# Early fusion with attention and experts: only batch 0 is prepared ahead of the attention loop

### What does this kernel compute?

```python
x: (4, 3, 224, 224)   txt: (4, 512, 128)
patches = x.reshape(4, 3, 8, 28, 8, 28).transpose(0, 2, 4, 1, 3, 5).reshape(4, 64, 2352)
tokens = concat([class_token, einsum('bpi,hi->bph', patches, W) + b]) * pos_embed      # (4, 65, 128)
h = concat([tokens, txt], axis=1)                                                      # (4, 577, 128)
n = layernorm(h)
q, k, v = n @ Wq, n @ Wk, n @ Wv                       # 8 heads; q and k have 64 columns a head, v 128
s = q k^T / 8;  s = where(s == 0, -1e9, s);  att = softmax(s)
y = (att v) @ Wo + bo + n
h = h + layernorm(y) * gamma + beta
n = layernorm(h);  route each row to the best of 8 experts by softmax(n @ Ws + bs)
out = h + prob_max * (gelu(n @ W1[e] + b1[e]) @ W2[e] + b2[e])
```

### Which lines change?

Ahead of the loop only batch 0 is prepared. Its patches are embedded with the operands swapped: the pixels are the stationary operand and the transposed weights move, so the tokens come out as rows. The pixels of the other batches are loaded later, GpSimd packs them contiguously in four pieces of seven pixel columns, and four fills of the loop embed them; VectorE adds up the pieces, and further fills turn them into rows and transpose the normalised rows of batches 1 to 3. Layer normalisation is done tile by tile with the batch statistics instructions, and no longer with wide reductions and squares on ScalarE. Keys of batch 0 are made in chunks, four of its ten value halves move into the loop, PSUM is named by eight banks, loads have another order and a semaphore each, and the expert weights are loaded once the last piece is embedded.

The core of the diff:

```diff
...
+    S0, S1, S2, S3, PREP, OUT, T0, T1 = range(8)
+    REGION_OF = {("text", 0): S0, ("queries", 0): S1, ("first",): PREP, ("chunk", 0, 0, 0): S2, ("chunk", 0, 1, 0): S3,
+                 ("tail",): OUT, ("chunk", 0, 0, 1): PREP, ("chunk", 0, 1, 1): OUT,
+                 ("chunk", 0, 2, 0): PREP, ("chunk", 0, 2, 1): OUT, ("half", 0, 0, 0): T0, ("half", 0, 1, 0): T1,
+                 ("half", 0, 2, 0): PREP, ("half", 0, 3, 0): OUT, ("half", 0, 4, 0): T0,
+                 ("chunk", 0, 3, 0): PREP, ("chunk", 0, 3, 1): OUT, ("half", 0, 0, 1): T1}
+    FILL_AT = {6: ("embed", 0), 7: ("text", 1), 9: ("embed", 1), 12: ("embed", 2), 15: ("embed", 3), 17: ("tokens",),
+               21: ("tails",), STEPS - 3: ("text", 2), 2 * STEPS - 3: ("text", 3)}
+    for t in range(1, NT):
+        FILL_AT[t] = ("half", 0, t, 1)
+    for n, i in enumerate((10, 13, 18, 22, 26, 28, 30, 33)):
+        FILL_AT[i] = ("chunk", 1, n % NX, n // NX)
+    for n, i in enumerate((11, 14, 19, 20, 23, 25, 27, 29, 31, 34)):
+        FILL_AT[i] = ("half", 1, n // 2, n % 2)
     for b in range(B):
         for t in range(NT):
             at = b * STEPS + t * H
             if b * NT + t + 1 < TILES:
                 FILL_AT[at] = ("queries", b * NT + t + 1)
-            if b + 1 < B:
+            if 0 < b < B - 1:
...
+        XC = V1[0:CI, H * D:H * D + 3 * PX // PIECES * (B - 1) * NPATCH].rearrange("p (n j m) -> p n j m", n=3, j=PX // PIECES)
...
+            load_pixels(0)
+            sp.dma_start(h_row[:, 0:NX, 0:D], txt[0].rearrange("(t p) d -> p t d", p=P)).then_inc(ld_txt[0], 16)
+            sp.dma_start(WqS[:, :], Wq).then_inc(ld_Wq, 16)
+            sp.dma_start(WkS[:, :], Wk).then_inc(ld_Wk, 16)
+            sp.dma_start(WvS[:, :], Wv).then_inc(ld_Wv, 16)
+            sp.dma_start(WoS[:, :, :], Wo.rearrange("(h v) d -> v h d", v=D)).then_inc(ld_Wo, 16)
+
+            def cross_queries(r):
+                sp.wait_ge(q_lo, 2 * (r + 1))
+                sp.dma_start(QX[K:2 * K, r % 2, :, :].bitcast(F32), QS[0:K, r % 2, :, :].bitcast(F32)).then_inc(q_crossed, 16)
+                sp.dma_start(QX[0:K, r % 2, :, :].bitcast(F32), QS[K:2 * K, r % 2, :, :].bitcast(F32)).then_inc(q_crossed, 16)
+
+            def load_text(b):
+                sp.dma_start(h_row[:, b * NT:b * NT + NX, 0:D],
+                             txt[b].rearrange("(t p) d -> p t d", p=P)).then_inc(ld_txt[b], 16)
+
+            cross_queries(0)
+            load_text(1)
+            for b in range(1, B):
+                load_pixels(b)
             for t, v in ((boS, bo), (gammaS, gamma), (betaS, beta), (bsS, bs)):
                 sp.dma_start(t[:, :], v.partition_broadcast(P)).then_inc(ld_small, 16)
             sp.dma_start(WsS[:, :], Ws).then_inc(ld_small, 16)
-
-            sp.wait_ge(pre_fill, 6)
+            load_text(2)
+            load_text(3)
...
+            for r in (1, 2):
+                cross_queries(r)
+                for e in range((r - 1) * E // 2, r * E // 2):
+                    sp.dma_start(by_expert[e * REGION:(e + 1) * REGION, :].rearrange("(t p) c -> p t c", p=P),
+                                 blank[:, :].unsqueeze(1).to_broadcast([P, REGION // P, ROW])).then_inc(ld_blank, 16)
+            cross_queries(3)
+            sp.wait_ge(filled, FILL["embed", PIECES - 1][0] + 1)
...
+            def pack_pixels(piece):
+                if piece == 0:
+                    for b in range(1, B):
+                        pool.wait_ge(ld_pixels[b], 16 * C)
+                if piece >= 3:
+                    pool.wait_ge(filled, FILL["embed", piece - 3][0] + 1)
+                n = PX // PIECES
+                every = X[:, GRID:B * GRID, :].rearrange("p g n -> p (g n)").rearrange("p (m j) -> p j m", j=PX)
+                nc.gpsimd.tensor_copy(XC[:, piece % 3, :, :], every[:, piece * n:(piece + 1) * n, :])\
+                    .then_inc(pixels_packed, 1)
+
+            for piece in range(3):
+                pack_pixels(piece)
+            pool.wait_ge(ld_small, 16 * 5)
             base(0)
             base(1)
...
+            def token_piece(piece):
+                n, region, _ = FILL["embed", piece]
+                dve.wait_ge(filled, n + 1)
+                to, got = tokT[:, NPATCH:], banks[region][:, 0:(B - 1) * NPATCH]
+                if piece == 0:
+                    nc.vector.tensor_scalar(to, got, tbS[:, 0:1], None, ALU.add).then_inc(free[region], 1)
+                else:
+                    dve.wait_ge(free[region], GIVEN["embed", piece - 1])
+                    nc.vector.tensor_tensor(to, got, to, ALU.add).then_inc(free[region], 1)
...
+            def place_token():
+                n, region, _ = FILL["first",]
+                dve.wait_ge(filled, n + 1)
+                to = h_v[0:NPATCH, 0, NX, :]
+                nc.vector.tensor_tensor(to, banks[region][0:NPATCH, 0:D], posS[0:NPATCH, :], ALU.mult)\
+                    .then_inc(free[region], 1)
+                dve.wait_ge(free[region], GIVEN["first",])
+                dve.wait_ge(tb_placed, 1)
+                nc.vector.tensor_tensor(to, to, tb_pos[0:NPATCH, :], ALU.add).then_inc(h_tail, 1)
+                dve.wait_ge(h_tail, 2)
+                ln_sums(1, [0])
...
-            pe.wait_ge(pre_evac, 5)
-            Xv = X.rearrange("p g (w j) -> p g w j", j=PX)
-            for part in range(2):
-                pe.wait_ge(ld_pixels[part], 16 * (B // 2) * C)
-                rows = slice(part * (B // 2) * GRID, (part + 1) * (B // 2) * GRID)
-                for j in range(PX):
-                    last = nc.tensor.matmul(Q[:, 0:B * NPATCH].rearrange("p (g w) -> p g w", w=GRID)[:, rows, :],
-                                            WtT[:, j, :], Xv[:, rows, :, j], start=(j == 0), stop=(j == PX - 1))
-            last.then_inc(pre_fill, 1)
-            pe.wait_ge(pre_evac, 6)
...
+            X0 = X[:, 0:GRID, :].rearrange("p g n -> p (g n)").rearrange("p (m j) -> p m j", j=PX)
+
+            def embed_first(first, end):
+                if first == 0:
+                    pe.wait_ge(ld_pixels[0], 16 * C)
+                for j in range(first, end):
+                    if j % 16 == 0:
+                        pe.wait_ge(wt_kept_act, j // 16 + 1)
+                    if j % 16 == 8:
+                        pe.wait_ge(wt_kept_dve, j // 16 + 1)
+                    last = nc.tensor.matmul(banks[PREP][0:NPATCH, 0:D], X0[:, :, j], WtT[:, j, :],
+                                            start=(j == 0), stop=(j == PX - 1))
+                if end == PX:
+                    last.then_inc(filled, 1)
...
+                if kind == "embed":
+                    piece = of[0]
+                    pe.wait_ge(pixels_packed, piece + 1)
+                    n = PX // PIECES
+                    for j in range(n):
+                        last = nc.tensor.matmul(to[:, 0:(B - 1) * NPATCH], WtT[:, piece * n + j, :], XC[:, piece % 3, j, :],
+                                                start=(j == 0), stop=(j == n - 1))
+                if kind == "tokens":
+                    pe.wait_ge(free[PREP], GIVEN["embed", PIECES - 1])
+                    for b in range(1, B):
+                        last = nc.tensor.transpose(to[0:NPATCH, (b - 1) * D:b * D], tokT[:, b * NPATCH:(b + 1) * NPATCH],
+                                                   ident[:, :])
...
+            pe.wait_ge(ld_patch_W, 16)
+            for g in range(4):
+                turn_patch_weights(g)
+            embed_first(0, 14)
+            fill("text", 0)
+            embed_first(14, 20)
+            fill("queries", 0)
+            embed_first(20, PX)
+            pe.wait_ge(ld_Wv, 16)
+            pe.wait_ge(wt_kept_act, 2)
+            for h in range(H):
+                last = nc.tensor.transpose(PTf[:, h * D:(h + 1) * D], WvS[:, h * D:(h + 1) * D], ident[:, :])
+            last.then_inc(wv_turned, 1)
+            fill("chunk", 0, 0, 0)
+            fill("chunk", 0, 1, 0)
+            pe.wait_ge(wt_kept_dve, 2)
+            fill("tail")
+            fill("chunk", 0, 0, 1)
             scores(0)
+            fill("chunk", 0, 1, 1)
             scores(1)
-            for before_loop, _ in BESIDE:
-                fill(*before_loop)
+            pe.wait_ge(wv_kept, 1)
+            pe.wait_ge(ld_Wo, 16)
+            for h in range(H):
+                last = nc.tensor.matmul(PTf[:, h * D:(h + 1) * D], WvT[:, h * D:(h + 1) * D], WoS[:, h, :],
+                                        start=True, stop=True)
+            last.then_inc(vo_made, 1)
+            fill("chunk", 0, 2, 0)
+            fill("chunk", 0, 2, 1)
+            fill("half", 0, 0, 0)
+            fill("half", 0, 1, 0)
+            fill("half", 0, 2, 0)
+            fill("half", 0, 3, 0)
             scores(2)
+            fill("half", 0, 4, 0)
+            fill("chunk", 0, 3, 0)
+            fill("chunk", 0, 3, 1)
+            fill("half", 0, 0, 1)
...
```

(241 more changed lines are left out.)

194 lines of the change are left out of this document (62 added, 132 removed).

### Where does the old version spend its time?

The page is one execution under the profiler, slowest core; times in us unless marked ns, Lnnn a source line. Parts: engine busy times, 40 slices in busy tenths (PEclk is TensorE's granted clock), DMA queues, the critical chain, the costliest instruction groups (busy, mean ns, idle before and its releaser), DMA issues. The chain is left out here.

```text
span 598.8 us, 12876 instructions
## 1 busy us (share of the span) xinstructions
PE 541.2 (90%) x4058; PEld 500.7 (84%) x4058; DVE 417.3 (70%) x1182; ACT 362.2 (60%) x852; POOL 171.7 (29%) x398
## 2 busy tenths in 40 slices
PE   4897699999999999999999999999999999159983
PEld 3895469999989999999998998999999998149883
DVE  2413577988978978978798887878888886224432
ACT  3103457766766776777677677676677665226651
POOL 3101000023133133133133223223423333724433
PEclk9557899999999999999999999999999999659997
DMA  9809499610110110110110110011011100064550
GB/s 264 192 0 302 111 272 276 151 37 2 41 41 6 37 41 3 37 40 7 37 41 14 29 39 18 24 41 41 1 43 37 42 5 3 9 202 158 184 197 11
DMA packets 41678, 45.47 MB, mean 76 GB/s; under 512 B 3365, under 2 KB 32527, under 8 KB 41484
## 3 DMA queue, kind: packets, MB, share of 16 engines
q1 hardware_dynamic: 37420, 40.32, 25.3%
q0 software_dynamic: 1792, 3.15, 1.8%
q10 hardware_dynamic: 2400, 1.18, 0.8%
HBM read 12.90 MB, written 13.60 MB: 44 GB/s over the span
## 5 line engine op out<-in xcount | busy, mean ns | idle before, releaser
L1114 PE MATMUL O<-V,stage 128*128 128x128 f32 (+1 forms) x1600 | 205.6, 275 | 0.8 <-DVE y_row L821 0.8
L1114 PEld LDWEIGHTS O<-V,stage 128*128 128x128 f32 (+1 forms) x1600 | 191.1, 192 | 1.9 <-issue 1.6
L452 ACT ACTIVATE stage<-PT 128x640 f32<-128x640 f32 x160 | 112.1, 700 | 22.8 <-PE PT L1100 22.0
L444 ACT ACTIVATE prob<-stage,rmax 128x577 f32<-128x577 f32 x160 | 123.6, 772 | 3.1 <-DVE rmax L803 2.2
L796 DVE TENSOR_SCALAR stage<-SL 128x577 f32<-128x577 f32 x160 | 119.7, 748 | 4.7 <-PE SL L1089 4.3
L803 DVE CUSTOM_DVE_ANT_0 stage<-SL,stage 128x577 f32<-128x577 f32 x160 | 120.6, 754 | 1.1
L1089 PE MATMUL SL<-KHL,QS 128*128 128x290 f32 x320 | 116.8, 379 | 4.3 <-issue 4.2
L1100 PE MATMUL PT<-ident,prob 128*128 128x128 f32 (+1 forms) x800 | 115.3, 275 | 0.9 <-ACT stage L452 0.2
L821 DVE SCALAR_TENSOR_TENSOR y_row<-O,rden,y_row 128x128 f32<-128x128 f32 x160 | 56.1, 351 | 62.5 <-PE O L1114 57.4
L1100 PEld LDWEIGHTS PT<-ident,prob 128*128 128x128 f32 (+1 forms) x800 | 93.1, 142 | 3.3 <-issue 3.3
L1089 PE MATMUL SL<-KHL,QX 128*128 128x290 f32 x320 | 90.9, 298 | 0.0
(11 more groups left out here) (163 smaller groups left out, 679.1 us busy)
## 6 DMA issues: line engine op xcount, KB each, us to landing
QX<-QS SPq DMA_DIRECT2D x40, 256.0 KB, 3.7
rows_by_expert<-blank SPq DMA_DIRECT2D x8, 1254.0 KB, 13.7
V<-stage SPq DMA_DIRECT2D x25, 322.0 KB, 2.7
stage<-in_x_dram SPq DMA_DIRECT2D x12, 196.0 KB
stage<-in_L_ffn_W_dram SPq DMA_DIRECT2D x1, 2048.0 KB, 8.4
stage<-in_L_tok_W_dram SPq DMA_DIRECT2D x1, 1176.0 KB, 5.4
V<-rows_by_expert SPq DMA_DIRECT2D x17, 66.0 KB, 2.0
h_row<-in_txt_dram ACTq DMA_DIRECT2D x4, 256.0 KB, 12.7
```

The costliest lines, as they stand in the source:

```text
L444: nc.scalar.activation(prob[:, g % 2, :], score[:, g % 2, :], ACT.Exp, bias=rmax[:, g % 2:g % 2 + 1], scale=-1.0, accum_out=den[:, g % 4:g ...
L452: nc.scalar.activation(pT[:, g % 2, :], PTf[:, 0:NT * P], ACT.Copy).then_inc(pt_evac, 1)
L1114: last = nc.tensor.matmul(O[:, 0:D], pT[0:n, g % 2, t * P:(t + 1) * P], Vt[b % 2][0:n, t, h * D:(h + 1) * D], start=(t == 0), stop=(t == NX))
```

### How fast was the old version?

| | |
|---|---|
| time of the profiled execution | 600.37 us, span 598.8 us |
| PE busy | 541.2 us (90%) |
| DVE busy | 417.3 us (70%) |
| ACT busy | 362.2 us (60%) |
| POOL busy | 171.7 us (29%) |
| mean granted TensorE clock | 0.937 |
| transpositions of the loop (L1100) | from 82.0 us to 504.7 us |
| embedding of the patches (L1009) | 26.7 us busy |

### Faster or slower?

New time over old: 0.9743, so faster.

The changed kernel takes 584.66 us (median of four runs, 583.55 to 585.34) against 600.09 us before (median of the three runs named above and a fourth), a ratio of 0.9743 with a 95% interval of 0.9721 to 0.9764: 15.4 us less.

What follows compares the result with a forecast made beforehand. TensorE was taken to set the loop's pace and to be the engine to watch before it; 600.3 us less 33 us from the earlier loop start plus 18 us of added loop work gave 585 us, range 576 to 594.

Steps and rivals of the forecast that it cites:

- The loop's start: Ahead of the loop: with batch 0 alone prepared there, the loop starts at 49 us, 33 us earlier than 81.99 us.
- Batch 0's embedding: Ahead of the loop: 28 embedding matmuls of 128 columns take 7.2 us, or 14 us at half clock.
- its added work: In the loop: added embedding matmuls, value halves and transpositions, together about 18 us, nearly all paid because TensorE has no slack.
- The 28 embedding matmuls of batches 1 to 3: In the loop: 28 matmuls of 192 columns at about 0.39 us each add 10.9 us.
- The other 8.9 us: In the loop: besides embedding, four value halves (4.2 us) and 18 transpositions (2.6 us) are added.
- The stretch behind the loop: After the loop: this stretch stays as it was.
- Late pixels or slow packing, the feared way to a slower kernel: GpSimd pieces take 8 us, not 3, embeds run at half clock: loop stalls some 20 us, 605 us; slower: 0.04.
- The step that missed: Ahead of the loop: embedding all four batches takes 26.66 us, all at half clock, counted among waiting or slow time.
- The swap of operands in batch 0's embedding: Ahead of the loop, in batch 0's embedding: the prediction lists no separate gain for it.

### Why the forecast held, and which step of it missed

The main cause of the gain: the embedding of batches 1 to 3 is now read from pixels that GpSimd has packed side by side, and it runs in the loop, where TensorE's granted clock is 1.00. Each embedding matmul stands in the trace as two passes. In the traces only packed pixels and full clock together make a pass of 192 columns take 0.174 us; with one of them missing it takes 0.33 to 0.36 us.

| | lower clock, 0.50 | full clock, 1.00 |
|---|---|---|
| pixels at a stride of 28 | 1.86 ns a column (26.66 us for 112 passes of 128, kernel before; 20.00 us for 56 passes of 192, put back ahead of the loop) | 1.89 ns (5.09 us for 14 passes of 192, packing taken out) |
| contiguous pixels | 1.69 ns (24.23 us for 112 passes of 128, neighbouring pixels in the kernel before); 1.70 ns (18.29 us for 56 passes of 192, neighbouring pixels ahead of the loop) | 0.91 ns (2.44 us for 14 passes of 192, changed kernel) |

In whole times: with these pixels read at a stride ahead of the loop, and the rest of the rewrite as it is, the kernel took 595.4 us; at a stride in the loop 597.2 us; packed in the loop 584.7 us. In the loop the packing is worth 12.6 us, and without it the move into the loop is worth nothing. The kernel before with contiguous pixels where it embedded took 597.6 us, only 2.5 us less than its 600.1 us; the clock there was 0.50 for the whole embedding. The rest of the rewrite, with the embedding of batches 1 to 3 put back ahead of the loop, is worth about 5.2 us (600.6 to 595.4 us): in that kernel TensorE is idle 12.5 us ahead of the loop and no longer 21.0 us, with the wait for pixels (4.8 us before) gone, while the loop is 9.3 us longer (423.0 to 432.3 us).

The Trainium skill (SBUF — State Buffer, section Door 1: The DMA port swizzle) says that SBUF has lines of 16 bytes and that each access that crosses to a new line pays a penalty. At a stride of 28 float32 elements, 112 bytes, each access does, and the trace agrees: 364 against 174 ns a pass at full clock.

Point by point:

- The loop's start was forecast at 49 us, 33 us earlier. It came at 49.4 us, 32.6 us earlier. Batch 0's embedding, put at 7.2 to 14 us by the clock, took 9.65 us, its first half at full clock. TensorE was busy 36.6 us ahead of the loop; of its 12.8 us of idle time 7.0 us lay ahead of the first weights and 5.8 us between the steps.
- The loop was to pay its added work whole, some 18 us. It grew by 18.8 us. The 28 embedding matmuls of batches 1 to 3 took 9.9 us where 10.9 us were forecast, and with 24 of them left out the kernel took 575.9 us, 8.8 us less, close to 24 times 0.354 us. The other 8.9 us (6.8 us forecast) were value halves, transpositions and 2.5 us more idle time of TensorE in the loop (2.9 to 5.4 us).
- The stretch behind the loop was to stay; it is 1.3 us shorter (94.1 to 92.8 us from the loop's last transposition to the end).
- The forecast hit the time closer than its terms deserve: 1.0 us too much for the embedding matmuls in the loop, 2.1 us too little for the rest of the loop and 1.3 us too much behind it nearly cancel.
- Late pixels or slow packing, the feared way to a slower kernel, did not come: a piece took 2.7 us, the bias was added by 50.0 us, ahead of the first head's sum at 54.2 us, and the clock in the loop stayed at 1.00.
- The step that missed is the reading of the old embedding as slow because of half clock. It named the clock and not the stride. The two limits lie close together there (1.86 and 1.69 ns a column), so lifting either alone brings little, and the same strided matmuls in the loop cost 0.364 us a pass at full clock. The forecast priced the loop's matmuls from other, contiguous ones, and that was right only because GpSimd packs the pixels. It counted the packing as a risk and not as what makes the price.
- The swap of operands in batch 0's embedding, to which the forecast gave no gain, has none: with it alone put back, the kernel took 584.5 us.

What stays open is why the clock is at its lower level ahead of the loop, and whether contiguous pixels there would do as well at the higher one: with neighbouring pixels ahead of the loop three executions took about 595 us and one, without a trace, 585.8 us. In the kernel before, TensorE waited 4.8 us for pixels just before the clock fell (1.00 from 14 to 16 us, 0.90 from 16 to 18 us, 0.50 from 18 to 20 us). The changed kernel no longer has that wait, and its clock fell too (0.69 from 18 to 20 us, 0.55 from 20 to 30 us).

### What carries over to other kernels?

A slow stretch of matmuls can stand under two limits at once, the granted clock and the stride of the moving operand; compare its time per column with that of contiguous matmuls at both clock levels before putting it down to either. Work moved into a loop that TensorE fills is paid whole, so move it only if it gets cheaper there, and here that took the packing, four copies of 2.7 us on an engine with time to spare. A change made of several parts can owe most of its gain to two that are each worth little alone: here at most 2.5 us each, and over 10 us together.

### What did the runs show of the hardware?

- A float32 moving operand at a stride of 112 bytes costs about 1.9 ns a column in passes of 128 and 192 columns, at either clock level (1.86 at 0.50, 1.89 at 1.00), twice the 0.91 ns of contiguous columns at full clock. In short passes of 64 strided columns, as with the swap of batch 0's operands put back, the clock does count: 3.79 us for 28 passes at 1.00 and 3.51 us for 16 at 0.50, 0.135 and 0.219 us a pass.
- Strided embedding in the loop can pull the clock down though TensorE is never idle: with the packing taken out it fell from 1.00 to 0.50 at the end of three of the four fills of 5.1 us or just behind them. Behind the first it was back at 1.00 by 78 us; in the fourth, from 111.5 to 116 us, it stayed at 1.00. With packed pixels it was 1.00 from 68 to 76 us, and its mean over the loop 1.00.
- Ahead of the loop the clock stayed at 0.50 while TensorE was busy for all of 22 us (18 to 40 us), with contiguous operands too. The Trainium skill (TensorE: Matmul & The Clock Gate, Part 1) says that the throttle is the default and activity releases it; the two levels agree with this trace, but that busy time did not bring the higher one.
